# A new order of all steps in an eight-core gated cross-attention and feed-forward kernel, with the closing waits of steps moved to their consumers

**Trace summary.** How to read it: one execution, slowest core, us unless ns; L and a number is a source line. 1 busy time by engine, 2 the same in 40 slices (tenths; PEclk the granted TensorE clock), 3 DMA queues, 4 the chain that set the end, 5 groups by cost and what they waited for, 6 DMA issues and landing times.

```text
span 337.6 us, 5229 instructions; the slowest of 8 cores (322.2 to 337.6 us)
## 1 busy us (share of the span) xinstructions
PE 293.3 (87%) x1840; PEld 214.6 (64%) x1840; DVE 216.4 (64%) x575; ACT 184.2 (55%) x278; POOL 85.5 (25%) x260
## 2 busy tenths in 40 slices
PE   0970885678989999999898899989999999999995
PEld 0540452653445688866666586667789767888884
DVE  1289757869656878585645997975785782274222
ACT  2337486534837782526594685464776747524331
POOL 5705737114621101123220201354011003210000
PEclk9985577588888888888889999999999999999999
DMA  6999840000020000000003000000000000000000
GB/s 172 288 319 342 204 60 0 0 1 3 2 24 7 0 2 1 3 0 2 0 2 31 31 3 1 2 0 2 0 0 34 2 0 2 0 2 32 2 0 31
DMA packets 22475, 13.55 MB, mean 40 GB/s; under 512 B 17777, under 2 KB 21297, under 8 KB 21938
## 3 DMA queue, kind: packets, MB, share of 16 engines
q1 hardware_dynamic: 22450, 13.23, 14.8%
HBM read 12.18 MB, written 1.05 MB: 39 GB/s over the span
## 4 chain that ended last, share of the span: by engine, by line
PE 69%; DVE 9%; POOL 8%; ACT 6%; issue 4%; DMA 1%; SPq 1%; POOLq 0%; DVEq 0%; ACTq 0%
PE ps L921 18%; PE ps L930 18%; PE ps L729 4%; DVE q_pad L1485 3%; PE ps L761 3%; PE ps L752 3%; PE ps L711 3%; PE ps L817 3%; PE ps L856 3%; PE ps L863 2%; PE ps L796 2%; PE ps L786 2%; PE ps L821 2%; PE ps L844 2%; POOL st_a L531 1%
## 5 line engine op out<-in xcount | busy, mean ns | idle before, releaser
L921 PE MATMUL ps<-y_t,moe_sb 128*128 128x256 f32 x288 | 71.7, 396 | 0.7 <-issue 0.7
L930 PE MATMUL ps<-moe_sb,relu_sb 128*128 128x256 f32 x288 | 71.2, 393 | 0.0
L921 PEld LDWEIGHTS ps<-y_t,moe_sb 128*128 128x128 f32 x288 | 55.9, 198 | 9.1 <-issue 1.2
L930 PEld LDWEIGHTS ps<-moe_sb,relu_sb 128*128 128x128 f32 x288 | 55.6, 197 | 9.1 <-issue 1.1
L1560 DVE SCALAR_TENSOR_TENSOR x_all<-ps,gate,x_all 128x256 f32<-128x256 f32 x64 | 28.0, 479 | 33.9 <-PE ps L930 33.7
L1096 ACT ACTIVATE relu_sb<-ps 128x512 f32<-128x512 f32 x36 | 21.5, 596 | 45.1 <-PE ps L921 45.1
L1217 POOL TENSOR_SCALAR_AFFINE_SELECT probs<-probs 128x256 f32<-128x256 f32 (+1 forms) x48 | 23.6, 506 | 45.5 <-ACT probs L962 43.8
L1485 DVE TENSOR_REDUCE q_pad<-ps 128x2 f16<-128x512 f32 (+1 forms) x48 | 29.8, 690 | 3.4 <-PE ps L711 3.3
L962 ACT ACTIVATE probs<-ps 128x512 f32<-128x512 f32 x48 | 24.8, 607 | 1.8 <-PE ps L711 1.8
L962 ACT ACTIVATE q_t<-ps 128x1024 f16<-128x1024 f16 x16 | 16.1, 1026 | 15.4 <-PE ps L752 15.4
L1098 ACT ACTIVATE relu_sb<-relu_sb 128x512 f32<-128x512 f32 x36 | 22.7, 632 | 1.1
(11 more groups left out here) (186 smaller groups left out, 505.9 us busy)
## 6 DMA issues: line engine op xcount, KB each, us to landing
moe_sb<-in_moe_t SPq DMA_DIRECT2D x2, 2304.0 KB, 17.4
probs<-in_w_t SPq DMA_DIRECT2D x2, 1024.0 KB, 9.8
x_all<-in_x SPq DMA_DIRECT2D x4, 256.0 KB, 12.5
ctx_all<-in_ctx_in SPq DMA_DIRECT2D x4, 256.0 KB, 6.2
v_all<-in_ctx_in SPq DMA_DIRECT2D x8, 128.0 KB, 5.0
out_x<-x_all SPq DMA_DIRECT2D x4, 256.0 KB, 2.2
wkv_sb<-in_wkv_t SPq DMA_DIRECT2D x1, 512.0 KB
b_sb<-in_b SPq DMA_DIRECT2D x1, 512.0 KB, 8.0
```

What stands on the lines that cost most here:

```text
L921: last = mm(up_ps[:, m * S:(m + 1) * S], moe1_sb[:, c, at + m * 128:at + (m + 1) * 128], y_t[:, c, u % BUFS, :], start=c == 0, stop=c == 1)
L930: last = mm(down_ps[:, t * 256:(t + 1) * 256], relu_sb[:, g % HIDDEN_BUFFERS, m, t * 128:(t + 1) * 128], moe2_sb[:, m, at:at + 256], start ...
```

**Old kernel.**

| what | value |
|---|---|
| time, median of 3 runs | 342.27 us (328.48, 342.27, 350.87) |
| profiled execution: span of the slowest core | 337.6 us (cores 322.2 to 337.6) |
| busy, slowest core: PE, DVE, ACT, POOL | 293.3, 216.4, 184.2, 85.5 us |
| expert matmuls (L921 and L930), slowest core | 71.7 and 71.2 us |
| causal masks (L1217), slowest core | 23.6 us, x48, mean 506 ns |
| core 6: span, mean granted clock | 326.4 us, 0.953 |
| core 5 (the slowest): span, mean granted clock | 337.6 us, 0.889 |

**Reference program.**

```python
# x, ctx: (32, 256, 256); layer 0: spectral cross attention and a ternary FFN; layer 1: causal attention and a mixture of experts
def xattn0(query, memory):
    s = sigmoid(norm(query)); 10 times: s = 3.9 * s * (1 - s)
    q = query * (1 + 0.1 * (s - 0.5)) * (1 + 0.1 * wave)
    Q, K, V = q @ Wq.T + bq, mem @ Wk.T + bk, mem @ Wv.T + bv
    Qf, Kf, Vf = fft(Q), fft(K), fft(V)                  # over the 256 tokens
    return ifft(hamilton(hamilton(Qf * filt, Kf * filt), Vf * filt)).real
def ffn0(x):                                             # both products in 8-bit rows, ternary weights
    return bitlinear(gelu(bitlinear(x, w1, b1)), w2, b2)
def xattn1(Q, K, V):                                     # 16 heads of 16, causal softmax
    return softmax(mask(q @ k.T / 4)) @ v
def ffn1(x):                                             # 8 experts (top 2, sigmoid gates) and a shared one
    return sum(gate[e] * (relu(x @ w1[e].T) ** 2 @ w2[e].T)) + relu(x @ cfc.T) ** 2 @ cproj.T
x = x + tanh(g_xattn[0]) * xattn0(layernorm(x), ctx)
x = x + tanh(g_ffn[0])   * ffn0(layernorm(x))
x = x + tanh(g_xattn[1]) * xattn1(layernorm(x), ctx, ctx)
x = x + tanh(g_ffn[1])   * ffn1(layernorm(x))
```

**Change tried.** All 15 spins and all steps of all stages stay; their order in the list is new. In the first half, the statistics and keys of sequences 1 to 3 move ahead of the first Hamilton product, the transform of sequence 1's query (a1 dft) ahead of int2_T of sequence 0, and ham0 to ham2 of sequence 1 ahead of the row maxima of sequence 0. Four spins instead of three stand before the first keys, and a fifth between sig and keys. Later the expert steps are spread in smaller pieces. Besides, the wait that closed some steps (ham, logistic, q_mat, x1, kv_mat, rank, gates) is now made at the start of the step that reads the result. Every addition on semaphores is the same, and no arithmetic is changed.

```diff
 ORDER = """
-w1 spin65
-a0 stats
-w1 spin50
+w1 spin65 spin50 spin19 spin89
 p0 ident
-a0 sig
-w1 spin19
+a0 stats sig
+w1 spin44
 a0 keys ctx
 p0 small
-a0 proj_kv logistic0 logistic1 logistic2 query
-k0 kv_mat kv_re kv_im
-a0 dft proj_q
+a0 proj_kv logistic0 logistic1 logistic2 query dft
+k0 kv_mat kv_re
+a0 proj_q nyquist
+k0 kv_im
 p0 sums
 f0 q_mat
-a0 nyquist
+a1 stats keys
 f0 ham0 ham1
 p0 wsum
-f0 ham2 ham3 spectrum inverse
-p0 round0 round1 clip0 clip1 ternary0
-a1 stats keys
-f0 x1 centre
+f0 ham2
+p0 round0
+f0 ham3 spectrum
+p0 round1 clip0
+a1 ctx
+p0 clip1
+a1 sig
+f0 inverse x1
+w1 spin64
+p0 ternary0
+f0 centre
 p0 ternary1
...
+f0 amax1 int2_cols
+w1 spin59
+f0 int2 int2_T
+k1 kv_im
+f0 ffn2
+b0 qstats
 a1 proj_q
-f1 q_mat ham0
-b0 query_T0 query_T1
-w1 spin16
-b0 max0 max1 max2
-f1 ham1
+f1 q_mat
+w1 spin66
+b0 qpad query_T0
+f1 ham0 ham1 ham2
+w1 spin55
+b0 query_T1 max0 max1 max2
 a1 nyquist
...
-f1 ham2 ham3 spectrum inverse
+f1 inverse
+a2 keys
+f1 x1 centre
 b0 mix1
...
```

```diff
+                def mark(self, ins):
+
                     self.k += 1
                     ins.then_inc(self.s, 1)
+
+                def settle(self):
+
                     dve.wait_ge(self.s, self.base + self.k)
+
+                def __call__(self, ins):
+                    self.mark(ins)
+                    self.settle()
...
                     if piece == 1:
-                        link_f(last)
+                        link_f.mark(last)
                 elif piece == 2:
+                    link_f.settle()
                     v.tensor_tensor(prod[:, 0], prod[:, 0], prod[:, 1], ALU.subtract)
-                    link_f(v.tensor_tensor(prod[:, 2], prod[:, 2], prod[:, 3], ALU.add))
+                    link_f.mark(v.tensor_tensor(prod[:, 2], prod[:, 2], prod[:, 3], ALU.add))
```

More of the change, by code:

```diff
@@ L80 @@
 ORDER = """
-w1 spin65
-a0 stats
-w1 spin50
+w1 spin65 spin50 spin19 spin89
 p0 ident
-a0 sig
-w1 spin19
+a0 stats sig
+w1 spin44
 a0 keys ctx
 p0 small
-a0 proj_kv logistic0 logistic1 logistic2 query
-k0 kv_mat kv_re kv_im
-a0 dft proj_q
+a0 proj_kv logistic0 logistic1 logistic2 query dft
+k0 kv_mat kv_re
+a0 proj_q nyquist
+k0 kv_im
 p0 sums
 f0 q_mat
-a0 nyquist
+a1 stats keys
 f0 ham0 ham1
 p0 wsum
-f0 ham2 ham3 spectrum inverse
-p0 round0 round1 clip0 clip1 ternary0
-a1 stats keys
-f0 x1 centre
+f0 ham2
[9 more added lines that the diff above has]
+f0 centre
 p0 ternary1
-w1 spin89
 f0 int1
[L104 to L111, removed]
+a1 proj_kv logistic0 logistic1
+f0 int1_T ffn1_0
+w1 spin16
+a1 logistic2
+f0 gelu0
 k1 kv_mat
-f0 amax1 int2_cols int2
 a1 query
-k1 kv_re kv_im
-f0 int2_T ffn2
+f0 amax0 ffn1_1
+k1 kv_re
+f0 gelu1
 a1 dft
-b0 qstats qpad
-a1 proj_q
-f1 q_mat ham0
-b0 query_T0 query_T1
-w1 spin16
-b0 max0 max1 max2
-f1 ham1
-a1 nyquist
-w1 spin59
-b0 max3 shift0 max4 exp0 max5 exp1 exp2
-w1 spin66
+f0 amax1 int2_cols
[4 more added lines that the diff above has]
+b0 qstats
+a1 proj_q
+f1 q_mat
[4 more added lines that the diff above has]
+b0 query_T1 max0 max1 max2
+a1 nyquist
+b0 max3
+f1 ham3
+w1 spin12
+b0 shift0
+w1 spin2
+b0 max4 exp0 max5 exp1 exp2
+f1 spectrum
+w1 spin42
 b0 shift1
-w1 spin55 spin12
+w1 spin31
 b0 exp3 mix0 exp4 exp5
-f1 ham2 ham3 spectrum inverse
+f1 inverse
+a2 keys
+f1 x1 centre
 b0 mix1
[L134 to L138, removed]
+a2 ctx
 f1 int1
 b0 heads
-a2 ctx
-f1 int1_T ffn1_0 gelu0
+f1 int1_T ffn1_0
 w1 spin4
 b0 y
+f1 gelu0
 a2 proj_kv
 f1 amax0 ffn1_1
+k2 kv_mat
 b0 moe
-a2 query
[L149 to L155, removed]
+f1 gelu1 amax1
+b0 logits
+f1 int2_cols
+k2 kv_re
+e0 up0 up1
+f1 int2
+a2 query
+e0 down0
 k2 kv_im
 f1 int2_T
-e0 gates up2
+e0 rank
+a2 dft
 f1 ffn2
@@ L161 @@
 b1 qstats
+e0 gates up2
+b1 qpad
 f2 q_mat
 e0 down1 up3
-b1 qpad
-e0 down2 up4
+f2 ham0
+b1 query_T0
+e0 down2
+b1 query_T1 max0
+e0 up4
+f2 ham1
 a2 nyquist
-f2 ham0 ham1
-b1 query_T0
+b1 max1 max2
+f2 ham2
+b1 max3
 e0 down3
[L170 to L173, removed]
+b1 shift0 max4
+e0 up5
+f2 ham3
+b1 exp0 max5
 f2 spectrum
[L175 to L180, removed]
+e0 down4
+b1 exp1 exp2 shift1
+f2 inverse x1
+b1 exp3 mix0
+f2 centre
+b1 exp4 exp5
 f2 int1
-e0 down5 up7
+e0 up6 down5
 f2 int1_T
-b1 mix0 exp4 exp5
-f2 ffn1_0 gelu0
-e0 down6 up8
 b1 mix1
+f2 ffn1_0
+a3 keys
+f2 gelu0
+b1 heads
 f2 amax0 ffn1_1
-e0 down7
-a3 keys
-b1 heads
+e0 up7
 a3 ctx
+b1 y
 f2 gelu1
-e0 down8
+e0 down6
 f2 amax1
 a3 proj_kv
-b1 y moe
 f2 int2_cols int2
-k3 kv_mat kv_re
+k3 kv_mat
+e0 up8
+b1 moe
+k3 kv_re
 f2 int2_T
-e1 up0 up1
+e0 down7
 k3 kv_im
+a3 query
+e0 down8
 f2 ffn2
+a3 dft
 b1 logits
-a3 query
 b2 qstats
-e1 rank
+e1 rank up0
+a3 proj_q
 b2 qpad
[L209 to L213, removed]
-a3 nyquist
[L215 to L219, removed]
-b2 shift1
[L221 to L224, removed]
+f3 q_mat
+e1 up1
+f3 ham0
+e1 down0 gates
+b2 query_T0 query_T1
+e1 up2
+b2 max0 max1 max2
+e1 down1
+f3 ham1
+e1 up3
+b2 max3
+f3 ham2
+b2 shift0
+e1 down2
+a3 nyquist
+b2 max4 exp0
+e1 up4
+f3 ham3
+b2 max5 exp1
+f3 spectrum
+b2 exp2
+e1 down3
+b2 shift1
+f3 inverse
+b2 exp3
+f3 x1
+b2 mix0
+f3 centre
+b2 exp4 exp5
+f3 int1
+e1 up5 down4
 f3 int1_T
@@ L228 @@
 b2 heads
-e1 up6 down5 up7
-f3 amax0 ffn1_1 gelu1
+f3 amax0
+e1 up6
+f3 ffn1_1
+e1 down5 up7
 b2 y
+f3 gelu1 amax1
 e1 down6 up8
-f3 amax1 int2_cols
 b2 moe
-f3 int2
+f3 int2_cols int2
 e1 down7 down8
@@ L239 @@
 f3 ffn2
[L240 to L245, removed]
+b3 qstats
+e2 up0 up1
+b3 qpad
+e2 down0 up2
+b3 query_T0
+e2 rank gates
+b3 query_T1
+e2 down1
+b3 max0 max1
+e2 up3
+b3 max2 max3
 e2 down2
@@ L248 @@
 e2 up4
-b3 max4 exp0 max5 exp1 exp2
+b3 max4 exp0 max5
 e2 down3
-b3 shift1
+b3 exp1 exp2 shift1
 e2 up5 down4
@@ L256 @@
 e2 up7
-b3 heads y
-e2 down6 up8 down7
+b3 heads
+e2 down6
+b3 y
+e2 up8 down7
 b3 moe
 e2 down8
+e3 up0 up1 down0
 b3 logits
-e3 up0 up1 rank down0 gates up2 down1 up3 down2 up4 down3 up5 down4 up6 down5 up7 down6 up8 down7 down8
+e3 rank gates up2 down1 up3 down2 up4 down3 up5 down4 up6 down5 up7 down6 up8 down7 down8
 """
@@ L527, in logistic @@
             n = STAT_GROUPS[g]
-            for _ in range(4 * r, min(4 * r + 4, LOGISTIC_STEPS)):
+            if r:
+                link.settle()
+            for series in range(4 * r, min(4 * r + 4, LOGISTIC_STEPS)):
+                if series > 4 * r:
+                    link.settle()
                 eng.tensor_scalar(OMS[:, n], SIG[:, n], -1.0, 1.0, ALU.mult, ALU.add)
                 link(eng.tensor_scalar(RS[:, n], SIG[:, n], LOGISTIC_R, None, ALU.mult))
-                link(eng.tensor_tensor(SIG[:, n], RS[:, n], OMS[:, n], ALU.mult))
+                link.mark(eng.tensor_tensor(SIG[:, n], RS[:, n], OMS[:, n], ALU.mult))
             if r == 2:
+                link.settle()
                 link(eng.tensor_scalar(MOD[:, n], SIG[:, n], 0.1, 1.0 - 0.05, ALU.mult, ALU.add))
@@ L577, in key_value_step @@
                 A.wait_drained(eng, it, ("proj_kv", 1))
-                link(quaternion_matrices(eng, mat_kv, raw_kv))
+                quaternion_matrices(eng, mat_kv, raw_kv).then_inc(steps, 1)
                 return
@@ L581, in key_value_step @@
             link.k = 1 if part == 0 else 4
+            eng.wait_ge(steps, 6 * it + link.k)
             products(eng, prod_kv[:, 0], key[:, 0], value[:, part])
@@ L591, in key_value_step @@
             last = eng.tensor_tensor(o[:, 2], k1[:, 2], k0[:, 3], ALU.subtract)
[L592 to L595, removed]
+            last.then_inc(steps if part == 0 else s_kv, 1)
         block = stack.enter_context(nc.Block())
@@ L947, in prepare @@
                                              accum_out=wsum[:, n:n + 1]).then_inc(s_sums, 1)
-                        act.wait_ge(s_sums, n + 1)
+                        if n == 0:
+                            act.wait_ge(s_sums, 1)
                 elif name.startswith("round"):
@@ L1122, in start @@
                     self.base, self.k = it * self.n, k
-                def __call__(self, ins):
+                def mark(self, ins):
                     self.k += 1
                     ins.then_inc(self.s, 1)
+                def settle(self):
                     pool.wait_ge(self.s, self.base + self.k)
+                def __call__(self, ins):
+                    self.mark(ins)
+                    self.settle()
             link_s = Chain(s_pool_stats, 2)
@@ L1247, in prepare_small @@
                 v.tensor_copy(mask_sb[:], mask_in)
-                step(v.tensor_scalar(bias_sb[:], bias_sb[:], float(S), None, ALU.mult), 1)
+                v.tensor_scalar(bias_sb[:], bias_sb[:], float(S), None, ALU.mult).then_inc(s_prep_steps, 1)
             def step(ins, n):
@@ L1322, in hamilton @@
                     v.tensor_tensor(mat_q[:, :, 0], k0[:, :, 0], k1[:, :, 1], ALU.subtract)
-                    link_f(v.tensor_tensor(mat_q[:, :, 2], k1[:, :, 2], k0[:, :, 3], ALU.subtract))
+                    link_f.mark(v.tensor_tensor(mat_q[:, :, 2], k1[:, :, 2], k0[:, :, 3], ALU.subtract))
             def spectrum():
```

(17 more changed lines are left out.)

**Forecast.** The prediction took TensorE to bound the kernel from about 120 us on. In the first 120 us, about 5 us off and 2.5 us on made 2 to 3 us less: 342.27 less 3, so 338 us, range 323 to 346.

**Outcome.** Change in run time: -1.1%.

The new kernel took 324.67 us (median of 4 runs, 324.06 to 344.22), the kernel before beside it 346.51 us (328.48 to 350.87). The high values of both come from executions in which the cores of one die were granted a lower clock; left out, the ratio of after to before is 0.9889, 95% interval 0.9851 to 0.9928. In two later series the kernel before had medians of 328.06 and 328.09 us. So the change is worth about 3.6 us of 328, or 1.1%.

A forecast was written before the change was run, and what follows sets the result against it.

The forecast's parts named there:

- What bounds: From about 120 us on, TensorE bounds the kernel, busy 19.84 of 20 us at full clock, above all in expert matmuls.
- No order of the steps shortens that: Behind about 120 us, reordering cannot shorten TensorE's work; the change can move only the first 120 us.
- 1 or 2 us: Stages after the first 120 us may give back this much more, in TensorE's small gaps.
- The head: First 120 us, where TensorE waits on other engines: about 5 us off, 2.5 us on, so 2 to 3 us less.
- The transform: Sequence 1's query transform, 1.89 us behind ffn2, moves into TensorE's 7.86 us wait for quantised hidden rows: about 1.9 us off.
- The clock that the forecast hoped to hold: If the moved query transform holds TensorE's clock up, the 3.67 us transposes shrink towards half: up to 1.8 us more off.
- The first inverse: Starts some 3 us later, about half regained by the shorter chain; if no gap absorbs it, 4 us slower, about 346 us.
- keys of three sequences: With these sequences' statistics (2.04 us), they stand ahead of the first Hamilton product and delay the first inverse.
- two more pairs of spins: Placed ahead of the first keys, they cost about 1 us.
- The masks: Taken from beside VectorE's products: ham2, ham3 and spectrum of sequence 1 give back at most 1.5 us.
- The waits: Moved to the step that consumes the result, they are worth tenths of a microsecond.
- 338 us: Forecast time of the whole kernel: 342.27 less 3 us, with a range of 323 to 346.

**Why the prediction was right in size and wrong in place.**

**The main cause.** The change gains 3.6 us of 328 (ratio 0.9889), and it gains them behind 110 us. With the new order there alone, and the old order ahead of it, the kernel took 324.8 us, ratio 0.9897; with the new order ahead of that point alone, 326.07 us, no better than with the moved waits and the old order throughout (326.23 us). Where the two parts meet, TensorE makes four transposes. Their start in the slowest core and the time from there to the end of a core, in one profiled execution of each kernel, split the gain (before: without cores 4 and 5, whose clock was low for long stretches):

| kernel | slowest core's start | to the end, clock kept | to the end, clock fallen |
|---|---|---|---|
| before | 109.94 us | 214.8 us (2 cores) | 216.4 to 216.5 us (4 cores) |
| old order, moved waits | 109.88 us | 214.6 to 214.7 us (8) | none |
| before, with two steps exchanged | 109.86 us | 214.5 to 214.7 us (8) | none |
| new order only ahead of this point | 109.80 us | 214.7 to 215.1 us (8) | none |
| new order only behind this point | 110.12 us | 213.1 to 213.2 us (8) | none |
| new order, old waits | 109.32 us | 213.2 to 213.3 us (6) | 216.3 us (2) |
| new kernel | 109.94 us | 213.1 to 213.2 us (8) | none |
| new kernel, first statistics ahead of the identity | 108.82 us | 213.1 to 213.2 us (7) | 214.7 us (1) |

So two things make up the gain. One, 1.7 us, is a fall of the clock that is gone: before, a pause of 1.62 us at 206 us was followed on four of six cores by eight matmuls mostly at 1.2 GHz (3.40 instead of 1.99 us). Setting one expert's second product ahead of a step of the causal exponentials, into that pause, and changing nothing else, removed the fall and gave 2.1 us. The other, 1.6 us, is the new order behind 110 us. TensorE's idle time between 120 and 200 us fell from 5.19 to 2.13 us, with most of its waits for row maxima, shifted queries and quantised hidden rows gone; about half of these 3.06 us reach the end. The new list sets VectorE's Hamilton products of one sequence singly between the row maxima of another, where the old one had them in pairs. That this is the move that removed the waits is a reading of the list; no run made it alone.

**What bounds: right.** The forecast said that TensorE sets the pace behind 120 us, at full clock. It does, but for one fall of the clock. **The conclusion drawn from it: wrong, and the step that failed.** "No order of the steps shortens that" was read from the one stretch from 220 to 240 us, 19.84 us busy of 20. The stretches ahead of it show 5.19 us of idle time from 120 to 200 and a clock of 0.91 from 200 to 220. All of the gain lay there. The forecast left "1 or 2 us" for later stages as an afterthought.

**The head: mis-sized, and its gain given back.** The forecast took about 5 us off and put 2.5 us on in the first 110 us; the new head alone gave nothing beyond the waits. The transform did move into the gap ahead of the transposes of the hidden rows, whose wait fell from 7.86 to 0.60 us, but TensorE then waited 3.58 us ahead of the transform and ran both at the low clock (3.75 and 3.68 us). The clock that the forecast hoped to hold was not held: 0.78 granted before, 0.67 after, between 60 and 80 us. The first inverse was to start some 3 us later and started 6.00 us later (35.38 and 41.38 us). The delay does not come from keys of three sequences: only those of sequence 1 moved up with the statistics. The start was missed too. The forecast charged about 1 us for two more pairs of spins, a term that no run took apart, and nothing for the copies of the identity, which now stand ahead of the first statistics on VectorE: these start at 7.99 instead of 4.11 us. With that one exchange undone the kernel took 322.76 us, 1.9 us less; the intervals of the two ratios (0.9798 to 0.9884 and 0.9851 to 0.9928) overlap a little, but the eight cores also reach the four transposes 1.9 us earlier in the mean (106.2 instead of 108.1 us). With the old order and the moved waits that mean is 108.2 us. By these figures the rest of the new head does save about 2 us, and the late first statistics give them back.

**The masks: wrong.** At most 1.5 us were to come back because GpSimd's causal masks would no longer run beside VectorE's Hamilton products. The addition in question did go from 0.73 to 0.42 us, but the next addition of the same chain, in the step that makes the spectrum, went up, from a mean of 424 to one of 915 ns, one of them at 1.99 us beside six masks, and TensorE waits 1.79 us behind it. The Trainium skill, page "SBUF — State Buffer", section "Who interferes with whom", says that a VectorE instruction with two inputs in SBUF contends with a GpSimd instruction that reads SBUF. The trace agrees: the lengthened addition has two SBUF inputs and takes 0.42 us alone and 1.99 us beside masks. The order did not keep the two apart in sequence 2. Taken together, the additions and subtractions from the Hamilton product to the spectrum took 14.8 us before (core 7) and 16.7 us after (core 0), so that the gain does not come from them.

**The waits: "tenths of a microsecond" was right of the work and wrong of the time.** From the four transposes to the end they took 0.1 to 0.2 us off a core that keeps its clock. But with the moved waits and the old order no core fell to the low clock at 206 us, and the kernel took 326.23 us, 1.8 us less. Why it did not fall is not shown; the pause there is only 0.12 us shorter. With the new order the waits add little: 325.1 us without them, 324.67 with them, in different series. The two parts of the change overlap; they do not add up.

**The time itself.** Direction and size of the change were forecast (2 to 3 us and 1 or 2 more; measured 3.6), but the agreement in size is luck: the 2 to 3 us were worked out for the first 110 us, which gave none, and a gain of the same size came from where the forecast saw hardly any. And 338 us was set in the middle of scattered runs. It should have been worked out from the lowest run of before: 328.48 less 3 is 325.5.

**What to carry to other kernels.**

Read an engine's idle time over the whole of the stretch where it is called the bound, not from its fullest slice: here 3.06 us less of idle time there were worth 1.6 us at the end. Look at what stands behind each pause as well as at the pause: here a pause cut by 0.6 us gave 0.1 to 0.3 us by itself and 1.7 us through the clock that no longer fell behind it, and one exchange of two steps did both. In a list that is the program order of all engines, look at the first instruction of each engine, too, for one that waits for a later transfer than the next.

**What the runs showed that was not expected.**

The same pause in the same program decides nothing for certain, and its length does not either. After 1.62 us, two cores of one execution kept the clock (322.2 and 322.7 us) and four lost it (325.1 to 326.4 us), at a cost of 1.7 us each; after 1.50 us, with the waits moved, all eight kept it. Ahead of the inverse, in the new order, two of eight lost it after 1.53 us, with the old waits, none after 1.79 to 1.82 us in the new kernel, and one of eight after 1.79 us with the first statistics back in front. The cores reach such a pause at different times: before, its end lies between 205.19 and 207.76 us. The Trainium skill, page "TensorE: Matmul & The Clock Gate", section "Part 1: The HAM clock gate", says that the activity window runs freely, so that one kernel gives different counts of slow matmuls from run to run. It is in keeping with that that the cores with the low mean clock are others in each execution of the kernel before. What tips a core, no run here shows.

That the slowest core is the metric turns such a chance into a cost: with eight cores it is enough that one of the later ones falls. In an early one the fall is hidden: the core that lost the clock with the first statistics back in front took 319.8 us, and the slowest took 322.0 us.
